# A graph layer on one core: limit checks moved into the routing loop, the attention loop started ahead of its merged matrix, high and low parts made elsewhere, one-hot ring put behind the attention buffers

## The diff under test

Five things change. The reductions and comparisons behind `fits` go into the routing loop's last steps on VectorE and TensorE, and every engine reads `fits` before attention. VectorE no longer waits for the merged matrix before attention: its two copies for it stand behind steps 0 and 1 of the attention loop. ScalarE makes the high parts of windows 0 to 39 inside the attention loop, five groups behind, in memory of queries already used, and the last twelve in block 0. The low parts are split one in four to VectorE and three in four to GpSimd, where it was half and half. The one-hot ring lies behind the attention's memory, and the first six of block 0's one-hot pairs are made in the last steps of the attention loop. The windows signal in fives, not eights.

```diff
-WL = 8
+WL = 5
+LEAD = 5
+SHARE = 4
+BEHIND = 2736
...
+        pb("behind_attention", [128, BEHIND])
+        oht = pb("oht", [128, RING + TAIL, 2, 128], BF16)
+        ohs = pb("ohs", [128, RING + TAIL, 2, 256], BF16)
...
# GpSimd
+            with gp.If(fast == 1):
+                gp.wait_ge(v_qs, G)
+                gp.memset(y_hi[:, :, D:D + 2].bitcast(F32), 1.0).then_inc(p_one, 1)
+                for w in range(NG):
+                    if w % SHARE:
+                        gp.wait_ge(a_hi, w + 1)
+                        gp.tensor_tensor(y_lo[:, w, :], y_raw[:, w, :], y_hi[:, w, 0:D].bitcast(F32), ALU.subtract).then_inc(p_lo, 1)
             gp.wait_ge(v_at, G)
...
-                for q in range(QP):
-                    g = 2 * q + 1
-                    gp.wait_ge(a_hi, g + 1)
-                    gp.tensor_tensor(y_lo[:, g, :], y_raw[:, g, :], y_hi[:, g, 0:D].bitcast(F32), ALU.subtract).then_inc(p_lo, 1)
# ScalarE
-            run(act, G, [(0, keep_turned)], peel=8)
...
+            act.wait_ge(r_fit, 1)
+            fast = act.value_load(fits[0:1, 0:1], min_val=0, max_val=1)
+            with act.If(fast == 1):
+                for g in range(G):
+                    keep_turned(g, g % 2)
+                    if g >= LEAD:
+                        for w in range(2 * (g - LEAD), 2 * (g - LEAD) + 2):
+                            high(w)
...
                 for q in range(QP):
-                    high(q)
-                    if q >= 2:
-                        counts(q - 2, q % 2)
-                for q in range(QP - 2, QP):
+                    for w in range(2 * (G - LEAD + q), min(2 * (G - LEAD + q) + 2, NG)):
+                        high(w)
                     counts(q, q % 2)
# TensorE
+            def fit():
+                pe.wait_ge(r_ready, 1)
+                pe.matmul(ps[0:1, 1, 0:1], good[:, 3:4], ones_f[:, 0:1], start=True, stop=True).then_inc(pe_fit, 1)
...
+                      AHEAD + 7, {NG + 2: fit})
+            pe.wait_ge(r_fit, 1)
+            fast = pe.value_load(fits[0:1, 0:1], min_val=0, max_val=1)
...
             run(pe, G, [(2, att), (0, turn_queries)], peel=8)
-            pe.wait_ge(v_at, G)
...
-                        pe.wait_ge(v_lo, q + 1)
-                        pe.wait_ge(p_lo, q + 1)
+                        mine = (2 * q + 1) // SHARE + 1
+                        pe.wait_ge(v_lo, mine)
+                        pe.wait_ge(p_lo, 2 * q + 2 - mine)
# VectorE, in windows() of the routing loop
+                v.wait_ge(r_r, NG)
+                then(v.tensor_reduce(top[:, 2:3], rank[:], mybir.AxisListType.X, ALU.max))
+                then(v.tensor_scalar(good[:, 0:1], top[:, 0:1], 128.0, None, ALU.is_le))
...
+                v.tensor_tensor(good[:, 3:4], good[:, 0:1], good[:, 2:3], ALU.mult).then_inc(r_ready, 1)
+            def fit():
+                v.wait_ge(pe_fit, 1)
+                v.tensor_scalar(fits[:], ps[0:1, 1, 0:1], 128.0, None, ALU.is_equal).then_inc(r_fit, 1)
...
-                      AHEAD + 7, {NG + 1: windows})
+                      AHEAD + 7, {NG + 1: windows, NG + 2: fit})
...
             v.wait_ge(r_fit, 1)
+            fast = v.value_load(fits[0:1, 0:1], min_val=0, max_val=1)
...
+            def keep_context():
+                v.wait_ge(pe_ct, 1)
+                v.tensor_copy(cbdT[:].rearrange("p c n -> p (c n)"), ps[:, 0, 0:256]).then_inc(v_ct, 1)
+            def keep_merged():
+                v.wait_ge(pe_m, 1)
+                v.tensor_copy(msb[:].rearrange("p c n -> p (c n)"), ps[:, 4, :]).then_inc(v_m, 1)
...
-            run(v, G, [(0, weigh), (1, invert), (4, add_attention), (0, add_heads), (1, scale), (0, bounded)], peel=8)
-            v.wait_ge(v_at, G)
...
+            attention = [(lag, G, work) for lag, work in ((0, weigh), (1, invert), (4, add_attention), (0, add_heads), (1, scale), (0, bounded))]
+            def first_slots(k):
+                def begin():
+                    if k == 0:
+                        columns(0)
+                    for q in (2 * k, 2 * k + 1):
+                        hot_slots(q, q, ring(q))
+                return begin
+            with v.If(fast == 1):
+                run_mixed(v, attention, 8, {0: keep_context, 1: keep_merged, G: first_slots(0), G + 1: first_slots(1), G + 2: first_slots(2)})
...
-                columns(0)
                 for q in range(QP):
-                    hot_slots(q, q, ring(q))
-                    low(q)
+                    if q >= 6:
+                        hot_slots(q, q, ring(q))
+                    for w in (2 * q, 2 * q + 1):
+                        if w % SHARE == 0:
+                            low(w)
```

More of the change, by code:

```diff
@@ L223, in gps_layer @@
         phase.close()
+        y_hi = pb("y_hi", [128, NG, D + 2], F32R)
+        cnt_T = [pb(f"cnt_T{k}", [128, 2, 2, 128], F32R) for k in range(2)]
+        phase.close()
+        agg2 = pb("agg2", [NB, NS, D + 1])
+        phase.close()
+        flat = y_raw.rearrange("p g d -> p (g d)")
+        w2_sb = flat[0:H + 1, 0:NE * (D + 1)].rearrange("p (e d) -> p e d", d=D + 1)
+        w1_sb = flat[:, W1_AT * D:W1_AT * D + 2 * NE * H].rearrange("p (c e h) -> p c e h", c=2, h=H)
+        xs = pb("xs", [128, XB, 2, XR])
+        xsn = pb("xsn", [128, 2, 2, D])
+        xsT = pb("xsT", [128, 2, 2, 2, 128])
+        w1_x = pb("w1_x", [128, 8, 2, H])
+        w2_x = pb("w2_x", [H + 1, 8, D + 1])
+        hT = pb("hT", [H + 1, 2, 2, 128])
+        ys = pb("ys", [128, XB, 2, D])
+        phase.close()
+        sb("behind_sums", [128, NG * (D + 2) + 2 * 512])
         fst = sb("fst", [NB, 2, 6])[:]
@@ L252, in gps_layer @@
         slot_u = sb("slot_u", [NB, NS], U32)[:]
[L255 to L265, removed]
+        cm = sb("cm", [NB, 2])[:]
+        cr = sb("cr", [NB, 2])[:]
         src2 = pb("src2", [128, EC], I32)
@@ L327, in gps_layer @@
         y_out = [sem(f"y_out{k}") for k in range(2)]
-        w_in = g_in
+        w_in = g_in + [sem(f"w_in{k}") for k in range(-(-NG // WL) - UN)]
         x_v = x.rearrange("(b s) d -> b s d", s=NS)
@@ L514, in _ @@
                              pattern=[[1, 128]], channel_multiplier=-1).then_inc(p_k, 1)
-            fast = gp.value_load(fits[0:1, 0:1], min_val=0, max_val=1)
             with gp.If(fast == 1):
-                gp.memset(y_hi[:, :, D:D + 2].bitcast(F32), 1.0).then_inc(p_one, 1)
-                for q in range(QP):
-                    g = 2 * q + 1
-                    gp.wait_ge(a_hi, g + 1)
-                    gp.tensor_tensor(y_lo[:, g, :], y_raw[:, g, :], y_hi[:, g, 0:D].bitcast(F32), ALU.subtract).then_inc(p_lo, 1)
                 for g in range(2):
@@ L693, in keep_turned, with high @@
                 act.copy(qsT[:, par].rearrange("p c n -> p (c n)"), ps[:, 2 + par, 0:500]).then_inc(a_qt, 1)
-            run(act, G, [(0, keep_turned)], peel=8)
[L697 to L703, removed]
+            def high(w):
+                if w % WL == 0:
+                    act.wait_ge(w_in[w // WL], 16 * min(WL, NG - w))
+                act.copy(y_hi[:, w, 0:D], y_raw[:, w, :]).then_inc(a_hi, 1)
+            act.wait_ge(r_fit, 1)
[6 more added lines that the diff above has]
+                            high(w)
+            with act.If(fast == 0):
+                run(act, G, [(0, keep_turned)], peel=8)
             def counts(n, par):
@@ L715, in tokens @@
                 act.copy(xfT.rearrange("p c n -> p (c n)"), ps[:, 4, 0:500]).then_inc(f_xt, 1)
-            act.wait_ge(v_at, G)
-            fast = act.value_load(fits[0:1, 0:1], min_val=0, max_val=1)
             with act.If(fast == 1):
                 for q in range(QP):
-                    high(q)
-                    if q >= 2:
-                        counts(q - 2, q % 2)
-                for q in range(QP - 2, QP):
+                    for w in range(2 * (G - LEAD + q), min(2 * (G - LEAD + q) + 2, NG)):
+                        high(w)
                     counts(q, q % 2)
@@ L827, in context @@
                 mm.then_inc(pe_cx, 1)
[L829 to L832, removed]
+            run_mixed(pe, [(2, NG, route), (AHEAD + 5, NS, context), (AHEAD + 3, NS, kvyz), (AHEAD + 2, NS, tr), (0, NG, ranks)],
+                      AHEAD + 7, {NG + 2: fit})
+            pe.wait_ge(r_fit, 1)
+            fast = pe.value_load(fits[0:1, 0:1], min_val=0, max_val=1)
             pe.wait_ge(s_w, 32)
@@ L950, in block_sums @@
                 add_up(n0 + (QP - 1), QP - 1, (QP - 1) % 2, False, True)
-            fast = pe.value_load(fits[0:1, 0:1], min_val=0, max_val=1)
             with pe.If(fast == 1):
@@ L1063, in windows @@
                 then(v.tensor_copy(window_ix[:], win_f[:]))
+                v.wait_ge(r_r, NG)
+                then(v.tensor_reduce(top[:, 2:3], rank[:], mybir.AxisListType.X, ALU.max))
+                then(v.tensor_scalar(good[:, 0:1], top[:, 0:1], 128.0, None, ALU.is_le))
+                then(v.tensor_scalar(good[:, 1:2], top[:, 1:2], 1.0, None, ALU.is_ge))
```

(31 more changed lines are left out.)

## The computation

```python
xn = layernorm(x)
# sum over the edges, counted, then two products
agg  = segment_sum(xn[src], dst, 6250); cnt = segment_sum(ones, dst, 6250)
gnn  = xn @ W1.T + b1 + (agg / max(cnt, 1)) @ W2.T + b2
# linear attention, 8 heads of 32
q, k = elu(xn @ Wq.T) + 1, elu(xn @ Wk.T) + 1;  v = xn @ Wv.T
D_inv   = 1 / max(q . k.sum(tokens), 1e-6)
context = k.T v                       # per head, 32 x 32
mix  = (q context * D_inv) @ Wproj.T + bproj
x    = x + gnn + mix
# 32 experts, the best one for each token
xf   = layernorm(x);  e = argmax(xf @ router_w.T + router_b)
out  = x + relu(relu(xf @ W1[e] + b1[e]) @ W2[e] + b2[e])
```

## Baseline

| what | value |
|---|---|
| time, median of 3 | 1416.1 us (1414.39 to 1416.87) |
| profiled execution: time, span | 1419.39 us, 1417.5 us |
| busy share PE, DVE, ACT, POOL | 93%, 82%, 48%, 44% |
| chain that ended last: PE, DVE, issue | 62%, 22%, 10% |
| its costliest lines | L889 21%, L890 21%, L879 9% |

### One profiled run, no edit

The page is one execution under the profiler, slowest core; times in us unless marked ns, Lnnn a source line. Parts: engine busy times, 40 slices in busy tenths (PEclk is TensorE's granted clock), DMA queues, the critical chain, the costliest instruction groups (busy, mean ns, idle before and its releaser), DMA issues.

```text
span 1417.5 us, 34553 instructions
## 1 busy us (share of the span) xinstructions
PE 1311.3 (93%) x9990; PEld 1181.3 (83%) x9990; DVE 1160.5 (82%) x4214; ACT 675.4 (48%) x1458; POOL 623.3 (44%) x726
## 2 busy tenths in 40 slices
PE   1899999999798899999999999999999999985994
PEld 0688888888577799999999999999999999974773
DVE  5999999998798978888778888888887778863773
ACT  1455555555125544444444444444444444432772
POOL 5688888887674312222222222222222222223776
PEclk9999999999899999999999999999999999985997
DMA  9300000000237400000000000000000000043651
GB/s 221 53 22 20 19 22 21 19 22 21 76 102 198 125 2 8 10 13 7 7 7 8 7 7 7 7 7 8 11 12 7 7 7 7 8 127 99 191 170 40
DMA packets 61980, 61.44 MB, mean 43 GB/s; under 512 B 22626, under 2 KB 56378, under 8 KB 61749
## 3 DMA queue, kind: packets, MB, share of 16 engines
q1 hardware_dynamic: 41702, 39.47, 11.0%
q0 software_dynamic: 12736, 19.80, 4.6%
q10 hardware_dynamic: 7504, 1.74, 0.6%
HBM read 30.97 MB, written 34.04 MB: 46 GB/s over the span
## 4 chain that ended last, share of the span: by engine, by line
PE 62%; DVE 22%; issue 10%; POOL 2%; DMA 2%; DVEq 1%; ACT 0%; ACTq 0%; POOLq 0%; SPq 0%
PE ps L889 21%; PE ps L890 21%; PE ps L879 9%; DVE ohr L1098 7%; PE ps L1016 3%; PE ps L1025 2%; PE ps L1006 1%; DVE ohs L1226 1%; DVE x_sb L1238 1%; DVE den L1179 1%; PE ps L801 1%; DVE nm L1120 1%; DVE kf L1133 1%; DVE oht L1225 1%; DMA dst_i<-in_dst 1%
## 5 line engine op out<-in xcount | busy, mean ns | idle before, releaser
L889 PE MATMUL ps<-y_hi,cnt_T 128*126 128x258 f32 x2600 | 698.4, 302 | 7.5 <-DVE x_sb L1238 7.5
L890 PE MATMUL ps<-y_lo,cnt_T 128*126 128x256 f32 x2600 | 645.0, 281 | 0.0
L709 ACT CAST cnt_T<-ps 128x512 fp32r<-128x512 f32 x650 | 379.4, 588 | 419.1 <-PE ps L879 416.0
L889 PEld LDWEIGHTS ps<-y_hi,cnt_T 128*126 128x126 f32 x2600 | 488.5, 188 | 17.0 <-DVE x_sb L1238 10.4
L890 PEld LDWEIGHTS ps<-y_lo,cnt_T 128*126 128x126 f32 x2600 | 487.0, 187 | 0.0
L1226 DVE TENSOR_SCALAR ohs<-iota_b,cols 128x256 bf16<-128x256 bf16 x1300 | 388.4, 299 | 0.0
L1225 DVE TENSOR_SCALAR oht<-iota_b,cols 128x128 bf16<-128x128 bf16 x1300 | 336.2, 259 | 7.8 <-PE ps L879 2.0
L879 PE MATMUL ps<-ohs,oht 128*128 128x256 bf16 x1300 | 250.6, 277 | 8.6 <-DVE ohs L1226 7.0
L566 POOL TENSOR_SCALAR fve<-x_sb 125x1 f32<-125x1 f32 x50 | 13.8, 276 | 323.9 <-DVE x_sb L1253 323.9
L465 POOL TENSOR_TENSOR vals<-ohI,vds 128x800 bf16<-128x800 bf16 x52 | 106.3, 2044 | 44.8 <-DVE ohI L1070 38.7
L879 PEld LDWEIGHTS ps<-ohs,oht 128*128 128x128 bf16 x1300 | 79.5, 98 | 39.7 <-DVE ohs L1226 12.9
(11 more groups left out here) (194 smaller groups left out, 2032.9 us busy)
## 6 DMA issues: line engine op xcount, KB each, us to landing
tokens_in<-nobody SPq DMA_DIRECT2D x2, 5200.0 KB, 30.9
xs<-tokens_in SPq DMA_DIRECT2D x40, 260.0 KB, 3.0
y_table<-yz SPq DMA_DIRECT2D x50, 125.0 KB
x_sb<-in_x SPq DMA_DIRECT2D x1, 4928.0 KB
y_raw<-in_w SPq DMA_DIRECT2D x1, 2088.1 KB
y_raw<-in_w SPq DMA_DIRECT2D x1, 2048.0 KB
out<-ys,xs POOLq DMA_INDIRECT x80, 2.4
y_raw<-y_table,window_ix POOLq DMA_INDIRECT x52, 2.7
```

The source lines that it names most:

```text
L709: act.copy(cnt_T[par][:].rearrange("p t h n -> p (t h n)"), ps[:, par, :]).then_inc(a_cn, 1)
L889: pe.matmul(ps[0:NB + 1, 2 + h, 0:D + 2], w, y_hi[:, g, :], start=(first and t == 0), stop=False)
L890: mm = pe.matmul(ps[0:NB + 1, 2 + h, 0:D], w, y_lo[:, g, :], start=False, stop=(last and t == 1))
```

## Expected

The prediction took attention to be bound by VectorE and the 24 later blocks by TensorE. Savings of 3 us at the bridge and 10.2 us in block 0, about 13 us, gave 1403 us, range 1398 to 1409.5.

## Timing with the edit

New time over old: 1.0109, so slower.

The changed kernel is slower: 1433.8 us median (1430.9 to 1435.6, 4 runs) against 1416.5 us (1414.4 to 1420.5), a ratio of 1.0109 with a 95% interval of 1.0088 to 1.0129, or about 15.5 us by that ratio. The profiled execution took 1432.52 us, its span 1430.5 us against 1417.5. Busy shares hardly move: PE 92%, DVE 82%, ACT 47%, POOL 44%.

What follows compares the result with a forecast made beforehand.

Steps and rivals of the forecast that it cites:

- The later blocks keep their pace: The 24 later blocks of the sums, taken as bound by TensorE: the change was expected not to alter their pace.
- The way to end slower: 24 later blocks: the ring's new place or new branches cost each 0.7 us, some 1420 us; chance of slower 0.02.
- Block 0 gains 10.2 us: Block 0 of the sums: 11.7 us less if TensorE set the pace, less 1.5 us for GpSimd slowing VectorE.
- Contention of GpSimd's low parts with the one-hots: Block 0: GpSimd's 39 low parts slow VectorE's one-hots; 1.5 us taken off the gain.
- The bridge gains 3 us: Routing into attention: 4.1 us spent on the merged matrix now overlap, less VectorE's two copies, 0.43 and 0.7 us.

## Review

### Why the prediction was wrong

The prediction was 1403 us, 13 us faster: 3 us at the bridge from routing into attention, 10.2 us in block 0, and nothing in the later blocks. The kernel is 1.1% slower, about 15.5 us. The main cause lies in a loop that the change left as it was. In each of the later blocks GpSimd's bias sum, which adds the biases to a later pair of token rows, now starts 0.03 us ahead of a one-hot of VectorE and holds it for 1.3 us; TensorE's counts wait for that one-hot, and blocks take 33.24 us, not 32.66. Over 23 blocks that is 13.2 us, and the two profiled spans differ by 13.0. With the sum alone moved ahead of GpSimd's two reciprocal roots, which it otherwise follows, the changed kernel's blocks took 32.73 us and the kernel 1418.2 us, a ratio to the kernel before of 1.0014 and not 1.0109. So 0.51 us of the 0.58 a block, 11.7 us in all, is the meeting of the two operations. The other 0.07 us stands in every profile with the new memory layout, also with the layout alone, and its cause stays open.

- **The later blocks keep their pace: wrong, and the step that made a loss of it.** They have the same instructions in the same order on VectorE. But the code ahead of the loop changed, the gap between VectorE's copy of the layer norm's mean and variance, which starts the roots, and its next one-hot went from 0.11 to 0.25 us, GpSimd's roots got shorter by 0.12 us in all, and the sum overtook the twelfth one-hot. With four semaphore increments that nobody waits for, ahead of the loop, the changed kernel took 1418.1 us (ratio 1.0002) in place of 1433.8 (1.0109), with the gap at 0.11 us and the sum behind the one-hot again; the new memory layout alone, in the kernel before, left it at 1418.3 us beside 1418.6.
- **The way to end slower.** It had the right place and nearly the right price (0.7 us a block, 1420 us) and a chance of 2%. The causes it gave, the ring's place or the new branches, were not it: the ring's place alone leaves the time as it was, and with ring and branches as they are but the sum moved blocks take 32.73 us. The trace of before held the warning: the sum started 0.20 us behind the start of the last one-hot of a run of twelve, and what it met next lost 0.56 us.
- **Block 0 gains 10.2 us: the term that failed.** From the last scaled query to block 1's first product the kernel before takes 51.6 us and the changed one 56.0 (427.44 to 483.47): 4.4 us more. Contention of GpSimd's low parts with the one-hots was priced at 1.5 us. They run back to back for 25.6 us, and a one-hot of 0.24 to 0.28 us mostly takes 0.6 to 1.4 us beside them; of the 24 one-hots put into attention's tail the last eleven were caught by it too, and the last attention sum came 4.5 us later than before. The estimate took mean durations from a stretch in which GpSimd paused between low parts, waiting for high parts; making the high parts early took those pauses away. With all low parts on VectorE the same stretch takes about 45.5 us, 6.1 us less than before, block 1 starts at 472.5 us, 11.0 us earlier than in the changed kernel, and the kernel takes 1408.0 us, a ratio of 0.9938 to the kernel before. So even without this contention the term was too large.
- **The bridge gains 3 us: right in kind and nearly in size.** Attention starts 5.2 us earlier, its first sum comes 4.2 us earlier and its last scaled query 3.9 us. The first loss is the two copies that VectorE now makes in between (0.33 and 0.59 us in the chain, where the prediction took off 0.43 and 0.7). TensorE's clock changes little here: in both kernels it is busy for 1.3 to 1.4 us of 360 to 364 us, then has a granted clock of about 0.5 (1.2 GHz) until 374 us in the changed kernel and 376 us before, and the first sum waits 1.76 us for it in both. What the bridge won is lost behind it, in the stretch of the last point.

What stays open: why the place of the code makes the gap, and the expert stage behind the blocks, which took 99 to 104 us over the eight profiles, 99.2 and 103.7 with the same code in two layouts, so that a few microseconds of any single span belong to no cause here. With the sum put between the two roots in the kernel before, the sum held a one-hot there too, blocks took 33.06 us in place of 32.66, and the kernel 0.4% longer (1423.9 us); the sign is as the cause says, the size two thirds of it.

### What to carry to other kernels

Where VectorE makes 16-bit one-hots as here, an operation given to idle GpSimd is not free: price it as a hold of VectorE for its whole length, and ask what used to make GpSimd pause. When a change outside a loop alters the loop's time, compare the two engines' order inside one turn first: a few hundredths of a microsecond can decide who holds whom, turn after turn. Put long GpSimd operations where VectorE has time to spare before another engine needs its work (with the sum moved, VectorE still waited 3.4 us for TensorE at the end of a block), so that no small shift can matter.

### What the runs showed of the hardware

- A GpSimd sum that starts first holds a VectorE one-hot to its end: sum at 719.74 us for 1.34 us, one-hot at 719.77 us for 1.39 us. The Trainium skill, page "SBUF — State Buffer", section "Who interferes with whom", says of GpSimd and a VectorE operation in a two-port mode that "Whoever issues first gets the shared pair for the whole instruction; the other fully blocks"; the trace agrees on the blocking, with these numbers, but no row shows which mode the one-hot runs in. The two `hot_e` operations took 0.97 us beside the sum and 0.41 us without it.
- The place of an identical loop in VectorE's code changes gaps inside it: 0.25 us between the copy and the next one-hot in the changed kernel, 0.11 to 0.12 us with four or twelve increments ahead of the loop. What makes the gap was not looked into.
